# A decoder layer on one core: third norm moved from VectorE to ScalarE and GpSimd, with more score heads between the output products and the next qkv product earlier

**Trace summary.** One profiled execution on the slowest core, in us unless ns is written; L12 is line 12 of the kernel. 1 busy time (PEld: TensorE's weight loads), 2 busy tenths in 40 slices (PEclk: granted clock), 3 DMA queues, 4 the chain that ended last, 5 costly groups with the idle time before them and its releaser, 6 DMA issues.

```text
span 1498.3 us, 32658 instructions
## 1 busy us (share of the span) xinstructions
PE 1315.5 (88%) x9538; PEld 887.2 (59%) x9539; DVE 983.9 (66%) x2626; ACT 658.0 (44%) x1213; POOL 670.2 (45%) x1136
## 2 busy tenths in 40 slices
PE   5699898998899988898877998886999999999993
PEld 2245355453454534545435665555888888888883
DVE  5869788687886987868833744444555555555551
ACT  2454664546545465454533565452322322322320
POOL 5262543624426245252432257662545545555551
PEclk9699999999999999999989999998999999999997
DMA  4000301203012021110313354552322232332234
GB/s 150 29 30 1 114 28 43 99 0 112 29 43 71 28 101 41 42 72 0 129 55 128 130 141 120 140 148 66 46 46 46 47 48 46 47 48 46 46 49 126
DMA packets 61774, 102.19 MB, mean 68 GB/s; under 512 B 7711, under 2 KB 51181, under 8 KB 59197
## 3 DMA queue, kind: packets, MB, share of 16 engines
q1 hardware_dynamic: 44685, 80.99, 16.8%
q0 software_dynamic: 17024, 20.53, 9.0%
HBM read 74.30 MB, written 31.60 MB: 71 GB/s over the span
## 4 chain that ended last, share of the span: by engine, by line
PE 65%; issue 9%; DVE 9%; POOL 8%; DMA 4%; ACT 3%; DVEq 0%; SPq 0%; POOLq 0%; ACTq 0%
PE ps L1735 14%; PE ps L1721 14%; PE ps L1491 8%; PE ps L1501 7%; PE ps L1455 5%; POOL slot_dram L1304 4%; DMA work_region<-in_wu 3%; PE ps L1421 3%; PE ps L1443 3%; DVE ps L628 2%; PE ps L1409 2%; PE ps L1654 2%; PE ps L1385 2%; DVE work_region L628 2%; POOL weights_region L1311 2%
## 5 line engine op out<-in xcount | busy, mean ns | idle before, releaser
L1187 ACT ACTIVATE work_region<-ps,bup 128x256 f32<-128x256 f32 x312 | 131.0, 471 | 320.7 <-PE ps L1721 316.4
L628 DVE CUSTOM_DVE_ANT_0 ps<-ps,work_region 128x512 f32<-128x512 f32 (+3 forms) x512 | 234.7, 522 | 15.6 <-PE ps L1421 12.6
L1735 PE MATMUL ps<-weights_region,work_region 128*128 x1872 | 219.3, 273 | 5.0 <-DVE work_region L962 0.5
L1721 PE MATMUL ps<-work_region,weights_region 128*128 128x256 f16 x1872 | 213.2, 274 | 1.1 <-DVE work_region L954 1.1
L1735 PEld LDWEIGHTS ps<-weights_region,work_region 128*128 128x128 f16 x1872 | 176.9, 98 | 38.7 <-issue 17.4
L1721 PEld LDWEIGHTS ps<-work_region,weights_region 128*128 x1872 | 184.4, 99 | 23.7 <-issue 1.3
L1048 ACT ACTIVATE weights_region<-ps 128x512 f32<-128x512 f32 (+1 forms) x256 | 166.6, 700 | 65.5 <-PE ps L1443 61.9
L1250 POOL TENSOR_SCALAR_AFFINE_SELECT weights_region<-weights_region 128x128 f32<-128x128 f32 x512 | 138.9, 300 | 120.6 <-ACT weights_region L1048 117.9
L1350 POOL DMA_INDIRECT res_dram<-work_region,g_dest x78 | 134.8, 1728 | 82.0 <-DVE work_region L976 64.4
L1209 POOL TENSOR_TENSOR rstd<-mv,minus_half 128x1 f32<-128x1 f32 x64 | 37.8, 591 | 279.9 <-DVE mv L534 279.9
L1421 PE MATMUL ps<-weights_region 128*128 128x512 f16 (+3 forms) x512 | 117.4, 318 | 33.9 <-DVE work_region L628 31.6
(11 more groups left out here) (157 smaller groups left out, 2059.2 us busy)
## 6 DMA issues: line engine op xcount, KB each, us to landing
work_region<-in_x SPq DMA_DIRECT2D x16, 512.0 KB, 3.5
weights_region<-in_ctx SPq DMA_DIRECT2D x8, 1024.0 KB, 5.7
weights_region<-in_ctxT SPq DMA_DIRECT2D x8, 1024.0 KB, 7.7
work_region<-in_wu SPq DMA_DIRECT2D x8, 1024.0 KB, 7.3
work_region<-in_wd SPq DMA_DIRECT2D x8, 1024.0 KB, 9.2
work_region<-in_xT SPq DMA_DIRECT2D x8, 512.0 KB, 4.3
x_dram<-work_region SPq DMA_DIRECT2D x8, 512.0 KB, 2.9
xh_dram<-work_region SPq DMA_DIRECT2D x8, 512.0 KB, 2.9
```

Of the source, the lines that this page charges most:

```text
L628: ins = nc.vector.tensor_tensor_reduce(ps[:, 3 + r, c:c + w], ps[:, 3 + r, c:c + w], mask[:, T - w:T], 1.0, -BIG, ALU.add, ALU.max, mx[:, ...
L1187: nc.scalar.activation(m_gelu[:, q % 2, f % 2, :], ps[:, q, (f % 2) * MB:(f % 2 + 1) * MB], ACT.Gelu, bias=bup[:, bass.ds(e, 1), f:f + 1]. ...
L1721: ins = nc.tensor.matmul(ps[:, f // 2, (f % 2) * MB:(f % 2 + 1) * MB], weights[:, 0, w, bass.ds(e, 1), c:c + P].rearrange("p o n -> p (o n)"),
L1735: ins = nc.tensor.matmul(ps[:, 4 + u, i * C:(i + 1) * C], a[:, f, i * P:(i + 1) * P], weights[:, 1, w, bass.ds(e, 1), f * C:(f + 1) * C].r ...
```

**Starting point.**

- median of 3 runs: 1492.63 us (1490.01 to 1493.17)
- the profiled execution: its time: 1500.02 us
- the profiled execution: its span: 1498.3 us
- mean granted TensorE clock: 0.956
- PE busy: 1315.5 us (88%)
- DVE busy: 983.9 us (66%)
- POOL busy: 670.2 us (45%)
- ACT busy: 658.0 us (44%)
- one batch of the loop, from one start of the transposes of the second norm (389.78 us) to the next (485.06 us): 95.3 us

**Reference program.**

```python
# x: (8, 512, 256); context: (8, 1024, 256); all float32
x = x + attention(layernorm(x))        # 16 heads of 16, causal, rotary + RMS norm of q and k
h = layernorm(x)
x = x + (gelu(h @ ctx.T) * (h @ ctx.T)) @ ctx
h = layernorm(x)                       # "third norm"; its rows go to the router and the experts
x = x + experts(h, router(h)) + 0.1 * shared_ffn(h)   # 8 experts, 2 chosen per row

def layernorm(x, eps=1e-5):
    m, v = mean(x, -1), var(x, -1)
    return (x - m) / sqrt(v + eps)
```

**Patch.** The third norm no longer uses DVE. ACT sums each row (`total3`), POOL makes the negative mean, ACT squares with accumulation (`spread3`), POOL makes the inverse root and the bias in three small operations, and ACT applies scale and bias (`norm3`). The second norm stays on DVE, but its addition of epsilon goes to POOL. All eight half-pieces of `xout` are followed by a head of scores; DVE reduces seven heads there (EARLY = 7, AHEAD = 8). The q and k products of the next batch's tiles 0 to 2 and the v products of tiles 0 and 1 lie in heads 8 to 15 (CUT = 8), with other PSUM banks. The transposes of the third norm's rows and the router product come one to four heads later. The load of the residual goes from the third to the fourth group of maxima.

```diff
-        AHEAD = 7
+        AHEAD = 8
 ...
-        EARLY = 5
-        CUT = 11
+        QK_BANK = (7, 3, 4, 3)
+        MAX_BANK = (7, 7, 7, 6)
+        EARLY = 7
+        CUT = 8
 ...
@@ SyncE: batch
                     if g == 3 and not first:
+                        load_res(b)
                         load_ctx(b)
 ...
@@ VectorE
             def moments(src, i, kind, signal, b, per, ready):
                 link(nc.vector.bn_stats(stats[:, i, :], src[:, i, :]), kind, signal, b, per)
                 dve.sem_inc(passed, 1)
-                link(nc.vector.bn_aggr(mv[:, i, :], stats[:, i, :]), kind, signal, b, per)
-                nc.vector.tensor_scalar(mv[:, i, 1:2], mv[:, i, 1:2], 1e-5, None, ALU.add).then_inc(ready, 1)
+                nc.vector.bn_aggr(mv[:, i, :], stats[:, i, :]).then_inc(ready, 1)
 ...
             def residual2(b, i):
                 dve.wait_ge(out_done, at(b, NT, i + 1))
                 nc.vector.tensor_tensor(res[:, i, :], res[:, i, :], ps[:, OUT_BANK[i], 0:C], ALU.add).then_inc(x2_ready, 1)
-                dve.wait_ge(x2_ready, at(b, NT, i + 1))
-                moments(res, i, "norm", norm_step, b, NORM, var_ready)
-
-            def norm3(b, i):
-                dve.wait_ge(rstd_ready, at(b, 2 * NT, NT + i + 1))
-                normalize(xn, res, i, xn3_ready)
 ...
-                residual2(b, 0)
                 if more:
                     maxima(n, 1)
-                norm3(b, 0)
-                residual2(b, 1)
-                if more:
-                    maxima(n, 2)
-                norm3(b, 1)
-                if more:
-                    maxima(n, 3)
-                residual2(b, 2)
-                if more:
-                    maxima(n, 4)
-                norm3(b, 2)
-                residual2(b, 3)
+                residual2(b, 0)
+                for i in range(1, NT):
+                    if more:
+                        maxima(n, 2 * i)
+                    if more and i < NT - 1:
+                        maxima(n, 2 * i + 1)
+                    residual2(b, i)
 ...
@@ ScalarE
+            def total3(b, i):
+                sc.wait_ge(x2_ready, at(b, NT, i + 1))
+                nc.scalar.activation(xn[:, i, :], res[:, i, :], ACT.Identity, accum_out=sum3[:, i:i + 1]).then_inc(sum3_ready, 1)
+
+            def spread3(b, i):
+                sc.wait_ge(mean3_ready, at(b, NT, i + 1))
+                nc.scalar.activation(xn[:, i, :], res[:, i, :], ACT.Square, bias=mean3[:, i:i + 1], scale=1.0 / 16,
+                                     accum_out=var3[:, i:i + 1]).then_inc(var3_ready, 1)
+
+            def norm3(b, i):
+                sc.wait_ge(bias3_ready, at(b, NT, i + 1))
+                nc.scalar.activation(xn[:, i, :], res[:, i, :], ACT.Identity, bias=bias3[:, i:i + 1],
+                                     scale=rstd3[:, i:i + 1]).then_inc(xn3_ready, 1)
 ...
-                xh_high(b, 0)
-                xh_high(b, 1)
-                norm3_T(b, 0)
+                for i in range(2):
+                    total3(b, i)
+                    spread3(b, i)
+                    norm3(b, i)
+                    xh_high(b, i)
                 if more:
                     maxT(n, 0)
+                norm3_T(b, 0)
+                total3(b, 2)
+                spread3(b, 2)
+                norm3(b, 2)
                 xh_high(b, 2)
 ...
@@ GpSimd
             def root2(b, i):
-                inverse_root(i, var_ready, at(b, 2 * NT, i + 1), rstd_ready)
+                pool.wait_ge(var_ready, at(b, NT, i + 1))
+                pool.sem_inc(passed, 1)
+                nc.gpsimd.tensor_scalar(mv[:, i, 1:2], mv[:, i, 1:2], 1e-5, None, ALU.add).then_inc(eps_added, 1)
+                pool.wait_ge(eps_added, at(b, NT, i + 1))
+                nc.gpsimd.tensor_tensor(rstd[:, i:i + 1], mv[:, i, 1:2], halves[:, 0:1], ALU.pow).then_inc(rstd_ready, 1)
+
+            def minus_mean3(b, i):
+                pool.wait_ge(sum3_ready, at(b, NT, i + 1))
+                pool.sem_inc(passed, 1)
+                nc.gpsimd.tensor_scalar(mean3[:, i:i + 1], sum3[:, i:i + 1], -1.0 / (16 * C), None, ALU.mult).then_inc(mean3_ready, 1)
 
             def root3(b, i):
-                inverse_root(i, var_ready, at(b, 2 * NT, NT + i + 1), rstd_ready)
+                pool.wait_ge(var3_ready, at(b, NT, i + 1))
+                pool.sem_inc(passed, 1)
+                nc.gpsimd.tensor_scalar(var3[:, i:i + 1], var3[:, i:i + 1], 1e-5, None, ALU.add).then_inc(eps3_added, 1)
+                pool.wait_ge(eps3_added, at(b, NT, i + 1))
+                nc.gpsimd.tensor_tensor(rstd3[:, i:i + 1], var3[:, i:i + 1], halves[:, 0:1], ALU.pow).then_inc(rstd3_ready, 1)
+                pool.wait_ge(rstd3_ready, at(b, NT, i + 1))
+                pool.sem_inc(passed, 1)
+                nc.gpsimd.tensor_scalar(bias3[:, i:i + 1], mean3[:, i:i + 1], rstd3[:, i:i + 1], 16.0, ALU.mult, ALU.mult).then_inc(bias3_ready, 1)
 ...
@@ TensorE
             def transposed(b, h):
                 scoresT(b, h)
                 if h + AHEAD < H:
                     scores(b, h + AHEAD)
-                if (h + AHEAD) % HG == 0 and h + AHEAD <= H:
+                if (h + AHEAD) % HG == 0 and h + AHEAD < H:
                     maxT(b, (h + AHEAD) // HG - 1)
-                if h % HG == 2 and h >= HG:
-                    values(b, h // HG - 1)
 ...
@@ TensorE: begin
-                else:
-                    for h in range(EARLY + 1, AHEAD):
-                        scores(b, h)
-                    tr3(before, 1)
+                if before is not None:
+                    pe.wait_ge(x2_ready, at(before, NT, NT))
                 for h in range(CUT):
-                    if before is not None and h == HG + 2:
-                        pe.wait_ge(logits_ready, at(before, 1, 1))
                     transposed(b, h)
-                    if before is not None and h < 2:
-                        tr3(before, 2 + h)
-                    if before is not None and h == 2:
+                    if before is not None and h in (0, 2, 4):
+                        tr3(before, 1 + h // 2)
+                    if before is not None and h == 6:
                         gate(before)
+                    if h == 6:
+                        values(b, 0)
+                if before is not None:
+                    pe.wait_ge(logits_ready, at(before, 1, 1))
 ...
@@ TensorE: finish
                 for h in range(CUT, H):
                     transposed(b, h)
                     if more:
-                        if h < CUT + KC:
-                            qk(n, 0, b, (h - CUT,))
-                        if h == CUT + KC:
-                            v(n, 0, b)
-                        if h == H - 1:
-                            qkv(n, 1, b)
+                        if h == 8:
+                            qk(n, 0, b, range(KC))
+                        if h == 9:
+                            v(n, 0, b)
+                        if h in (10, 11):
+                            qk(n, 1, b, (h - 10,))
+                        if h == 12:
+                            v(n, 1, b)
+                        if h in (14, 15):
+                            qk(n, 2, b, (h - 14,))
+                    if h == 8:
+                        maxT(b, NG - 1)
+                    if h == 9:
+                        values(b, 1)
+                    if h == 13:
+                        values(b, 2)
                 values(b, NG - 1)
                 if more:
-                    qkv(n, 2)
+                    qk(n, 3, b, range(KC))
+                    v(n, 2, b)
                 for i in range(NT):
                     project(b, i)
                 if more:
-                    qkv(n, 3)
+                    v(n, 3, b)
 ...
-                xout(b, 0, 0)
-                if more:
-                    ready(n)
-                    scores(n, 0)
-                xout(b, 0, 1)
-                if more:
-                    scores(n, 1)
-                xout(b, 1, 0)
-                xout(b, 1, 1)
-                if more:
-                    scores(n, 2)
-                xout(b, 2, 0)
-                if more:
-                    scores(n, 3)
-                xout(b, 2, 1)
-                if more:
-                    scores(n, 4)
-                tr3(b, 0)
-                xout(b, 3, 0)
-                if more:
-                    maxT(n, 0)
-                xout(b, 3, 1)
-                if more:
-                    scores(n, 5)
+                for i in range(NT):
+                    for part in range(2):
+                        if i == 3 and part == 0:
+                            tr3(b, 0)
+                        xout(b, i, part)
+                        if more:
+                            if i + part == 0:
+                                ready(n)
+                            scores(n, 2 * i + part)
+                            if i == 2 and part == 1:
+                                maxT(n, 0)
```

(70 more changed lines are left out.)

81 lines of the change are left out of this document (52 added, 29 removed).

**Forecast.** DVE was taken to set the pace from the output products to the last maxima, PE behind them. 7 x 3.5 - 2 = 22.5 us gained gave 1470 us, range 1456 to 1487.

**After the run.** Slower: a run takes 1.4% more time than it did.

| | before | changed |
|---|---|---|
| median | 1492.43 us (4 runs, 1490.01 to 1493.17) | 1513.08 us (4 runs, 1512.24 to 1513.80) |
| ratio to before, 95% interval | | 1.0141 (1.0123 to 1.0159) |
| profiled execution, span | 1498.3 us | 1512.1 us |
| mean granted clock | 0.956 | 0.949 |
| DVE busy | 983.9 us | 938.8 us |

What follows compares the result with a forecast made beforehand.

Steps and rivals of the forecast that it cites:

- The last head's maxima end 4 us earlier: Output products to last maxima: DVE, freed of norm work, does two more heads of maxima early; about 4 us per batch.
- its strongest way to be wrong: Start of heads: ACT's norm delays first exponentials 2 us, second norm's PE chain grows 2.5 us per batch; near 1500 us.
- VectorE's freed time, 5.6 us per batch, becomes 3.5 us of gain per batch: Third norm's statistics and normalisation leave DVE, near 1.4 us per tile, 5.6 us per batch; net gain 3.5 us per batch.
- half of 1.7 us: Stretch with granted clock 0.93: half of its clock loss of 1.7 us per batch should go.
- The output products get 1 us longer: Output products: two more heads of scores there cost about 1 us per batch.
- Behind the last maxima PE is the limit and the sum is the same: Rest of heads, values, qkv: PE limits, sum unchanged, since tile 2's q and k product replaces tile 0's.
- The end of the batch gains nothing: Project, residual, statistics, root, normalisation chain sets the time; DVE saves 0.2 us per tile, POOL gets more; counted zero.
- 2 us once, at the last batch: Third norm's longer way over ACT and POOL, near 5 us per tile, is hidden except in the last batch: some 2 us.

Runs made afterwards that it cites:

- the kernel without the stall: First values product and its transpose moved behind head 15, against the changed kernel with GpSimd's weight split behind the last norm: 1481.67 us, ratio 0.9928.

**Why the prediction was wrong.**

The measured ratio is 1.0141 (1.0123 to 1.0159), 20.6 us slower; the forecast was 22.5 us faster.

**The main cause.** With AHEAD = 8 the scores of head 14 lie ready on PE's side before the first values product, but VectorE's program still has the transpose of that product behind head 13's maxima. VectorE stands there 3.28 us in each batch (the stall); head 14's maxima, head 15's scores and its maxima move back by that; PE waits 0.83, 0.37 and 0.31 us, and in most batches the q and k product behind runs at half clock (3.45 us instead of 1.88). The forecast had no term for this; it assumed that VectorE fills its freed time with maxima. The test is a pair of runs. With GpSimd's split of a shared weight moved behind the last norm, the changed kernel took 1508.1 us, ratio 1.0089 (1.0056 to 1.0121); with that one line of VectorE's program moved behind head 14 as well, it took 1483.0 us, ratio 0.9940 (0.9920 to 0.9960). The batch went from 95.4 to 92.5 us, where the kernel before takes 94.3 us. By the ratios the stall cost 22 us, about the whole loss. The line moved with the split at its old place was not run; by the three ratios it would be near 0.999 (an estimate, 1.0141 x 0.9940 / 1.0089). So the stall explains the slowdown, and it takes the order on GpSimd besides to turn it into a gain.

In the kernel before (AHEAD = 7) the same place cost VectorE 0.91 us, since no scores lay ready behind the transpose. The diff changes AHEAD and the heads around it but not this line, and that could have been seen in the two programs side by side. The trace agrees with the Trainium skill, "PSUM — Partial Sum Buffer", section "Engine vs sequencer instructions", that VectorE's queue is strictly first in, first out: head 14's scores were complete for 2.9 of VectorE's 3.28 us and it didn't take them.

**The last head's maxima end 4 us earlier.** This step failed. It took the time that VectorE saves as time gained, because VectorE was busy 21.84 of 23.80 us. In the changed kernel the last maxima end 43.6 us behind the batch's first output product where it was 44.7 us before (means of seven batches): 1.1 us. Besides the stall, ACT had become a second engine at the limit: PE's wait for exponentials rose from about 1 us to 3 us per batch, and from the table load at 442.98 us to 456.9 us, seven heads of exponentials, ACT was busy 13.85 of 13.89 us. The first exponentials start 3.1 us behind the first transposed scores, behind the norm of tile 2 and a table load of 1.28 us; before it was 2.1 us, with the same load. The Trainium skill, "ScalarE: Activation LUTs", section "What ACT_TABLE_LOAD costs", has about 1283 ns for the load, as the trace does, and about 1380 ns for a drain besides, which does not show here: the exponential starts at 444.27 us, right behind the load. The forecast had named ACT as its strongest way to be wrong, with a delay of 2 us for the first exponentials and 2.5 us in the second norm, to near 1500 us; the delay is 1.0 us and the second norm did not get longer. That ACT and VectorE were equally near is shown by two runs. With the split moved and the norm put back on VectorE the kernel took 1505.8 us, not told apart from 1508.1; PE's waits for VectorE's maxima went from 14.6 to 31.5 us and those for ACT's exponentials from 21.3 to 2.3 us. With the norm's statistics left out altogether, and the stall still there, the batch was 3.4 us shorter. So the stall is not the only way to remove the loss; whether the two gains add was not measured.

**VectorE's freed time, 5.6 us per batch, becomes 3.5 us of gain per batch.** The size of the work was right (DVE is 45 us less busy over eight batches), its worth was not. (The forecast's own terms, 4 us less 1 us plus half of 1.7 us, make 3.85 and not 3.5.) In the kernel without the stall the batch is 92.04 us with the norm on ACT and POOL and 92.45 us with it on VectorE: the move is worth 0.4 us per batch, and it costs about 4 us once, at the last batch.

**The output products get 1 us longer.** Off in the other direction: the stretch from the first output product to the first transposed scores fell from 22.67 to 19.82 us. Part is the norm (1.6 us come back when it returns to VectorE). The rest is in the order: in the kernel before PE waited 1.80 us and twice 0.37 us for VectorE's maxima in the batch looked at, and made the transposes of one more tile of the third norm there; the changed kernel has no wait and is busy 19.60 of 19.80 us, with two more heads of scores. The hidden products also fell by 1.4 us on average. 1.0 us of it is that they took 21.9 instead of 20.2 us in four of seven batches of the kernel before; in the one looked at, eight of these products had the half clock (5.35 instead of 3.65 us). Together 4.2 us per batch were gained ahead of the heads, and 5.4 us lost in them.

**Behind the last maxima PE is the limit and the sum is the same.** This step failed as well. From the end of the last maxima to the next projection it is 22.7 us where it was 19.0 us before. The forecast let the q and k product of tile 2 replace that of tile 0; but the product of tile 0 starts only 1 us before the last maxima end (463.82 and 464.84 us), so both lie behind. Four q and k products and seven heads of transposed scores stand between there and the projection, where it was three and six. That PE's own work is not the limit there is shown by a run: with the product of tile 2 put back behind the last values product, and that of tile 3 behind the projection, the heads were as long (43.94 against 43.88 us in one batch), with gaps in its place, the stretch from the transpose of the last maxima to the projection kept its 20.5 us in most batches, and the kernel was not faster (ratio 1.0144, 1.0100 to 1.0189). The plainest sign is the kernel with the first values product and its transpose behind head 15: there the last maxima do end 5.0 us earlier than before the change, more than forecast, and the batch is 2.3 us shorter, since 23.1 us follow them and not 19.0.

**The end of the batch gains nothing.** This was right: 9.48 us before, 9.37 us after from the projection to the hidden products. Which of the small changes there balance was not separated; moving GpSimd's rotary products of tile 2 away from the roots gained 0.29 us there and lost 0.45 us in the next stage.

**2 us once, at the last batch.** It was 6.2 us from the last projection to the first shared product. 3.9 of them vanished when GpSimd's split of a shared weight (4.48 us) went behind the last norm. In the changed order that split stood in the middle of a chain that now passes through GpSimd:

```profile
817.91 4.48 POOL L1296 TENSOR_TENSOR w_shared<-weights_region,w_shared 128x512 f16<-128x512 f32 x4
822.47 0.23 POOL L1247 TENSOR_SCALAR work_region<-work_region 128x1 f32<-128x1 f32 x1
```

Counted from the last batch's first output product, which leaves out a difference in the stages ahead, it is 22.8 us before, 30.7 us in the changed kernel, 26.7 us with the split moved and 23.0 us with the norm on VectorE. So the norm's longer way costs 3.7 us where the forecast had 2, and the split's place 4.0 us.

**The first batch** was forecast at zero and cost 4.9 us (first projection at 106.74 against 101.86 us). 1.4 us of it lie ahead of the first scores (50.85 against 49.45 us), where kernels with the changed order scatter from 49.95 to 51.79 us without a relation to what was moved. 1.8 us are one more head of scores ahead of the first transposed ones (14.06 against 12.27 us). The remaining 1.7 us are the stall: from the first scores to the first projection it is 56.04 us with the split alone moved and 54.08 us with the transpose moved too.

**The sum.** The stall accounts for about 2 us in the first batch and 2.9 us in each of seven, 1.7 us of that the wait itself and the rest mostly PE's clock behind it: 22 us. The end of the first part accounts for 6.2 us, 3.9 of them the order on GpSimd, and the first batch for 3 us more. Against them stand the gains of the change, about 1.8 us per batch. Left open is what decides in which part of the heads the clock falls: in the first batch of the changed kernel's loop it fell among the waits of the first heads, in the next five in the q and k product.

**What to carry to other kernels.**

When the distance by which one engine runs ahead is changed, go through the in-order programs of all the others and ask at each wait whether work lies ready behind it; here one transpose left at its old place was the difference between a gain of 0.6% and a loss of 0.9%. Before moving work off the busiest engine, compare the receiver's load in that same stretch: here the wait moved with the work (33.8 us for the two engines together with the norm on VectorE, 35.9 us with it on ACT and GpSimd). And when a forecast has an event end earlier, check what lies behind it in the new order: the last maxima could be brought 5.0 us forward, and the batch got 2.3 us shorter. In a last iteration with nothing behind it, a chain that passes through one more engine meets whatever that engine has in its program.

**What had not been expected of the hardware.**

The half clock can lie in another stage than in the kernel before and cost as much as the wait itself. In the changed kernel the q and k product at head 8 ran at 1.2 GHz (granted clock 0.53; 3.45 to 3.53 us in four batches), behind waits of 0.83, 0.37 and 0.31 us and a stretch in which PE waited for exponentials at nearly every head; with the stall gone it took 1.88 us in all six batches read, and with the stall there either length came, within one execution (1.88 us four times and 3.07 and 3.32 us in the run with the rotary product moved). The fall of the clock cost 1.6 us when it came in this product and 0.2 to 0.3 us when it came among the waits of the first heads. The kernel before lost its clock there (0.57 from 437.9 to 441.0 us), behind a wait of 1.8 us: four transposed scores took 1.27 us and 0.71 us elsewhere, and such a batch was 0.3 us longer from the first output product to the transpose of the last maxima than one with the full clock there (44.9 against 44.6 us).

An activation with accumulation is followed by a separate read of the accumulator of 0.19 us, and of two small POOL operations that depend on each other the second starts 0.1 to 0.2 us behind the first. Four of them and three ACT passes made a tile's third norm 3.7 us long (4.2 us with the cast behind it) where the passes themselves take 1.5 us:

```profile
440.56 0.21 POOL L1252 TENSOR_SCALAR work_region<-work_region 128x1 f32<-128x1 f32 x1 [0.82 <-ACT work_region L1061]
440.85 0.57 POOL L1254 TENSOR_TENSOR work_region<-work_region 128x1 f32<-128x1 f32 x1
441.63 0.26 POOL L1257 TENSOR_SCALAR work_region<-work_region 128x1 f32<-128x1 f32 x1 [0.21 <-POOL work_region L1254]
```
